# Expert weights split on two other engines in halves, a router worked partly in PSUM, and 1/std of x1 by a power on the Pool

### What does this kernel compute?

```python
# x: (8, 1024, 512)   adj: (8, 1024, 1024)   float32
def L0(x, adj, mean_rel, prec_rel, W):                 # W: (4, 128, 512)
    diff = (adj[..., None] - mean_rel) ** 2
    w = jnp.exp(-0.5 * diff / (1e-14 + prec_rel ** 2))
    w = w / jnp.sum(w, axis=-1, keepdims=True)         # over the 4 Gaussians
    ws = jnp.sum(w, axis=2)                            # (8, 1024, 4)
    return einsum('bknd,nod->bkno', ws[..., None] * x[:, :, None, :], W).reshape(8, 1024, 512)

def L1(x, adj, router_w, router_b, expert_w, gamma, beta):   # 4 experts of 512 x 512
    scores = x.mean(axis=1) @ router_w + router_b
    top1 = jnp.argmax(scores, axis=-1)                 # one expert for each batch
    out = adj @ (x @ expert_w[top1])
    # mean and variance of out over the batches of one expert, for each column
    y = (out - m) * rsqrt(var + 1e-5) * gamma[top1] + beta[top1]
    return relu(y)

x = layernorm(x + L0(x, adj, ...))                     # "x1"
x = layernorm(x + L1(x, adj, ...))
```

### Which lines change?

The high part of each expert is now made by ACT instead of the Pool, and high and low parts are made in halves, one half a step, in steps 1 to 8. Expert 0 is loaded ahead of the loop, and the last expert is loaded to another buffer. The score vector of the router and a copy of the index vector lie in PSUM; comparison and addition of the index are one DVE instruction, so that the router takes five small steps. The pair of ACT instructions (Ln, Exp) that made 1/std of x1 is gone; the Pool works it as a multiply-add and a power.

```diff
+        sc, sc_place = ps_s[0:1, 16:16 + E], ps_s[0:1, 24:24 + E]
...
-                    sp.wait_ge(dve_wlo, E)
+                    sp.wait_ge(dve_wlo, 2 * (E - 1))
...
+            load_expert(0)                       # ahead of turn_adj(0)
...
-                if n < E:
-                    sp.dma_start(expert_in[:, n, :]..., expert_w...[n]).then_inc(experts_landed[n], 16)
-                e = n - EXPERT_LAG - 2
-                if 0 <= e < E:
-                    sp.wait_ge(dve_wlo, e + 1)
+                if n in (0, 2, 4):
+                    load_expert(n // 2 + 1)
+                if n in (3, 5, 7, 9):
+                    e = (n - 3) // 2
+                    sp.wait_ge(dve_wlo, 2 * e + 2)
...
# Pool, norm_pair(p)
-                pool.wait_ge(act_rstd, p + 1)
+                pool.wait_ge(dve_mv, 2 * p + 2)
+                g.tensor_scalar(rstd[:, p % 2, :], y_mv[:, p % 2, :, 1], X1_SCALE ** -2, LN_EPS * (X_SCALE / X1_SCALE) ** 2,
+                                ALU.mult, ALU.add).then_inc(pool_var, 1)
+                pool.wait_ge(pool_var, p + 1)
+                g.tensor_tensor(rstd[:, p % 2, :], rstd[:, p % 2, :], minus_half[:], ALU.pow).then_inc(pool_rstd, 1)
...
# Pool, step n
-                e = n - EXPERT_LAG
-                if 0 <= e < E:
-                    pool.wait_ge(experts_landed[e], 16)
-                    g.tensor_scalar(planes(e)[:, 0, :], expert_in[:, e, :], W_SCALE, 1.0, ALU.mult,
-                                    ALU.mult).then_inc(pool_whi, 1)
...
# ACT, step n, behind its three squares
+                if 1 <= n <= 2 * E:
+                    e, part_ = expert_half(n - 1)
+                    act.wait_ge(experts_landed[e], 16)
+                    s.activation(planes(e)[:, 0, part_], expert_in(e)[:, part_], ACT.Copy, scale=W_SCALE).then_inc(act_whi, 1)
...
-                    s.activation(ln_var[:], y_mv[:, p % 2, :, 1], ACT.Ln, bias=eps_x1,
-                                 scale=X1_SCALE ** -2).then_inc(act_lnv, 1)
-                    act.wait_ge(act_lnv, p + 1)
-                    s.activation(rstd[:, p % 2, :], ln_var[:], ACT.Exp, scale=-0.5).then_inc(act_rstd, 1)
...
# DVE, route(n, k)
                 if k == 1:
-                    step = v.reduce_max(sc_max[:], sc[:], AX_X)
+                    step = v.reduce_max(sc_max[:], sc, AX_X)
                 if k == 2:
-                    step = v.tensor_scalar(sc[:], sc[:], sc_max[0:1, 0:1], float(E), ALU.is_lt, ALU.mult)
+                    step = v.scalar_tensor_tensor(out=sc_rank[:], in0=sc, scalar=sc_max[0:1, 0:1], in1=iota_f[:],
+                                                  op0=ALU.is_lt, op1=ALU.add)
                 if k == 3:
-                    step = v.tensor_tensor(sc[:], sc[:], iota_f[:], ALU.add)
-                if k == 4:
-                    step = v.tensor_reduce(sc_idx[:], sc[:], AX_X, ALU.min)
+                    step = v.tensor_reduce(sc_idx[:], sc_rank[:], AX_X, ALU.min)
...
-                    v.tensor_copy(sc_int[0:1, b % 2:b % 2 + 1], sc_idx[:])
-                    v.tensor_scalar(hot_row[:, b, :], iota_f[:], sc_idx[0:1, 0:1], None,
+                    v.tensor_scalar(sc_int[0:1, b % 2:b % 2 + 1], sc_idx[:], float(E), None, ALU.mult)
+                    v.tensor_scalar(hot_row[:, b, :], sc_place, sc_idx[0:1, 0:1], None,
                                     ALU.is_equal).then_inc(dve_route, 1)
...
# DVE, step n
-                e = n - EXPERT_LAG - 1
-                if 0 <= e < E:
-                    dve.wait_ge(pool_whi, e + 1)
-                    v.scalar_tensor_tensor(out=planes(e)[:, 1, :], in0=expert_in[:, e, :], scalar=W_SCALE, ...)
+                if 1 <= n <= 2 * E:
+                    e, part_ = expert_half(n - 1)
+                    dve.wait_ge(act_whi, n)
+                    v.scalar_tensor_tensor(out=planes(e)[:, 1, part_], in0=expert_in(e)[:, part_], scalar=W_SCALE, ...)
```

More of the change, by code:

```diff
@@ L35 @@
 RING = 6
-EXPERT_LAG = 2
 Z_LAG = 10
@@ L93, in gnn_program @@
         root_sq = sb("root_sq", [P, NK])
-        eps = sb("eps", [P, 4])
+        eps = sb("eps", [P, 3])
+        minus_half = sb("minus_half", [P, 2])
         wsum = sb("wsum", [P, 2, NK])
@@ L99, in gnn_program @@
         neg_mean = sb("neg_mean", [P, 2, 2])
-        ln_var = sb("ln_var", [P, 2])
         rstd = sb("rstd", [P, 2, 2])
@@ L112, in gnn_program @@
         sumT = sb("sumT", [P, C])
-        sc = sb("sc", [1, E])
+        sc_rank = sb("sc_rank", [1, E])
         sc_max = sb("sc_max", [1, 1])
@@ L129, in gnn_program @@
         b_bias = sb("b_bias", [P, NB, C])
-        eps_x1, eps_bn, eps_out, pad = (eps[:, k:k + 1] for k in range(4))
+        eps_bn, eps_out, pad = (eps[:, k:k + 1] for k in range(3))
         ps_t = ctx.enter_context(nc.psum_tensor("ps_t", [P, 2, 512], F32))
@@ L150, in gnn_program @@
         act_ln, act_rec, act_z, act_o = (sem(f"act_{k}") for k in ("ln", "rec", "z", "o"))
-        act_w0, act_lnv, act_rstd = sem("act_w0"), sem("act_lnv"), sem("act_rstd")
+        act_w0 = sem("act_w0")
         act_bn, act_relu, act_lnv2, act_rstd2, act_out = (sem(f"act_{k}") for k in ("bn", "relu", "lnv2", "rstd2", "out"))
@@ L159, in gnn_program @@
         dve_y2, dve_stat2, dve_mv2 = (sem(f"dve_{k}") for k in ("y2", "stat2", "mv2"))
-        pool_const, pool_whi, pool_nmr = sem("pool_const"), sem("pool_whi"), sem("pool_nmr")
+        act_whi, pool_const, pool_nmr = sem("act_whi"), sem("pool_const"), sem("pool_nmr")
+        pool_half, pool_var, pool_rstd = sem("pool_half"), sem("pool_var"), sem("pool_rstd")
         pool_as, pool_ah, pool_al = (sem(f"pool_{k}") for k in ("as", "ah", "al"))
@@ L209, in y_row @@
             return y_buf[i][t // G][:, t % G, :]
-        expert_in = flat(adjT[:, 1], "h t n").bitcast(F32).rearrange("p (e n) -> p e n", e=E)
+        early_in = flat(adjT[:, 1], "h t n").bitcast(F32).rearrange("p (e n) -> p e n", e=E)
+        late_in = flat(w_sel[:], "a c n").bitcast(F32)
         plane_buf = [flat(x1p[:, 1], "h t n").rearrange("p (e a n) -> p e a n", e=2, a=2),
@@ L216, in planes, with expert_in, expert_half @@
             return plane_buf[e // 2][:, e % 2]
+        def expert_in(e):
+            return early_in[:, e, :] if e < E - 1 else late_in
+        def expert_half(i):
+            return i // 2, slice(i % 2 * C * D // 2, (i % 2 + 1) * C * D // 2)
         w0_banks = [ps_z[:, 0, :], ps_z[:, 1, :], ps_o[:], ps_s[:]]
@@ L287, in turn_x, with load_expert @@
                                        flat(x_cut[:, m % 2], "h c n")).then_inc(x_turned[m % 2], 16)
+            def load_expert(e):
+                sp.dma_start(expert_in(e).rearrange("p (c k) -> p c k", c=C),
+                             expert_w.rearrange("e (c p) k -> e p c k", p=P)[e]).then_inc(experts_landed[e], 16)
             load_adj(0)
@@ L328, in _ @@
                     turn_x(n + 2)
-                if n < E:
-                    sp.dma_start(expert_in[:, n, :].rearrange("p (c k) -> p c k", c=C),
-                                 expert_w.rearrange("e (c p) k -> e p c k", p=P)[n]).then_inc(experts_landed[n], 16)
-                e = n - EXPERT_LAG - 2
-                if 0 <= e < E:
-                    sp.wait_ge(dve_wlo, e + 1)
+                if n in (0, 2, 4):
[3 more added lines that the diff above has]
+                    sp.wait_ge(dve_wlo, 2 * e + 2)
                     sp.dma_start(w_planes[e].rearrange("p a c k -> p a (c k)"), planes(e)).then_inc(planes_stored, 16)
@@ L432, in norm_pair @@
             def norm_pair(p):
-                pool.wait_ge(act_rstd, p + 1)
+                pool.wait_ge(pool_half, 1)
+                pool.wait_ge(dve_mv, 2 * p + 2)
[3 more added lines that the diff above has]
+                g.tensor_tensor(rstd[:, p % 2, :], rstd[:, p % 2, :], minus_half[:], ALU.pow).then_inc(pool_rstd, 1)
                 g.tensor_scalar(neg_mean[:, p % 2, :], y_mv[:, p % 2, :, 0], -1.0, 1.0, ALU.mult, ALU.mult).then_inc(pool_neg, 1)
                 pool.wait_ge(pool_neg, p + 1)
+                pool.wait_ge(pool_rstd, p + 1)
                 for m in (2 * p, 2 * p + 1):
@@ L449, in norm_pair @@
                     g.tensor_tensor(x1p[:, b % 2, 1, t, :], row, x1p[:, b % 2, 0, t, :], ALU.subtract).then_inc(pool_1l, 1)
+            g.memset(minus_half[:], -0.5).then_inc(pool_half, 1)
             g.memset(ident[:], 0.0).then_inc(pool_const, 1)
@@ L630, in _ @@
             v.memset(ones_h[:], 1.0)
-            v.memset(eps_x1, LN_EPS * (X_SCALE / X1_SCALE) ** 2)
             v.memset(eps_bn, BN_EPS)
@@ L658, in split_w0 @@
                 dve.wait_ge(pool_const, 3)
-                v.tensor_copy(iota_f[:], iota_i[:]).then_inc(dve_w0, 1)
+                v.tensor_scalar(iota_f[:], iota_i[:], 1.0 / E, None, ALU.mult).then_inc(dve_w0, 1)
+                dve.wait_ge(dve_w0, C)
+                v.tensor_scalar(sc_place, iota_i[:], 1.0 / E, None, ALU.mult).then_inc(dve_w0, 1)
             done = [0]
@@ L689, in route @@
                     dve.wait_ge(pe_score, b + 1)
```

(37 more changed lines are left out.)

### Where does the old version spend its time?

The page is one execution under the profiler, slowest core; times in us unless marked ns, Lnnn a source line. Parts: engine busy times, 40 slices in busy tenths (PEclk is TensorE's granted clock), DMA queues, the critical chain, the costliest instruction groups (busy, mean ns, idle before and its releaser), DMA issues.

```text
span 955.5 us, 12470 instructions
## 1 busy us (share of the span) xinstructions
PE 777.6 (81%) x3922; PEld 367.2 (38%) x3922; DVE 802.9 (84%) x1706; ACT 802.1 (84%) x845; POOL 613.7 (64%) x651
## 2 busy tenths in 40 slices
PE   1433459899899989998999899989998999967652
PEld 1111113344344434443444344434443444425542
DVE  1898887999999999999999999999999922139995
ACT  4977898899989989998999899989998711129997
POOL 6499989888878777887888788878886220000000
PEclk9966669999999999999999999989998999986775
DMA  7598886877777768876877697778775101798896
GB/s 214 140 275 218 241 207 166 217 183 194 200 200 201 189 185 201 202 182 176 221 189 198 160 241 193 178 181 216 189 174 132 35 1 35 285 343 338 294 378 231
DMA packets 262677, 191.18 MB, mean 200 GB/s; under 512 B 210002, under 2 KB 210258, under 8 KB 261074
## 3 DMA queue, kind: packets, MB, share of 16 engines
q1 hardware_dynamic: 262322, 190.38, 72.2%
q10 hardware_dynamic: 288, 0.00, 0.0%
HBM read 91.52 MB, written 48.50 MB: 147 GB/s over the span
## 4 chain that ended last, share of the span: by engine, by line
ACT 42%; DVE 25%; POOL 12%; issue 10%; PE 9%; DMA 1%; ACTq 0%; DVEq 0%; POOLq 0%; SPq 0%
DVE ps_t L772 10%; DVE wgt L740 9%; ACT wgt L500 9%; ACT wgt L506 8%; ACT ps_t L515 5%; PE ps_z L920 5%; ACT adj_in L500 3%; ACT ps_t L517 3%; DVE x_in L759 3%; POOL adj_cut L419 2%; ACT adjT L605 2%; PE ps_o L936 2%; PE ps_t L936 2%; POOL adj_in L414 2%; POOL x_turn L430 1%
## 5 line engine op out<-in xcount | busy, mean ns | idle before, releaser
L920 PE MATMUL ps_z<-adjT,x1p 128*128 128x512 f16 x1536 | 347.0, 383 | 0.0
L905 PE MATMUL ps_h<-w0T,x_turn 128*128 128x512 f16 x768 | 206.4, 426 | 101.0 <-DVE x_in L759 79.1
L772 DVE TENSOR_TENSOR ps_t<-ps_t,wgt 128x1024 f32<-128x1024 f32 x192 | 236.2, 1230 | 18.3 <-ACT ps_t L511 11.1
L740 DVE SCALAR_TENSOR_TENSOR wgt<-wgt,ps_t 128x1024 f32<-128x1024 f32 x192 | 225.0, 1216 | 22.2 <-ACT ps_t L517 22.2
L920 PEld LDWEIGHTS ps_z<-adjT,x1p 128*128 128x128 f16 x1536 | 150.9, 99 | 184.2 <-issue 9.2
L500 ACT ACTIVATE wgt<-adj_in,neg_mu 128x1024 f32<-128x1024 f32 x192 | 205.7, 1134 | 8.5 <-issue 6.3
L506 ACT ACTIVATE wgt<-wgt 128x3072 f32<-128x3072 f32 x64 | 176.2, 2754 | 0.0
L905 PEld LDWEIGHTS ps_h<-w0T,x_turn 128*128 128x128 f16 x768 | 78.1, 106 | 218.2 <-issue 125.4
L936 PE MATMUL ps_o<-zT,w_sel 128*128 128x512 f16 x684 | 157.0, 379 | 2.2 <-DMA w_sel<-w_planes 2.2
L419 POOL TENSOR_TENSOR adj_cut<-adj_in,adj_cut 128x1024 f16<-128x1024 f32 x64 | 136.4, 2132 | 5.4
L479 POOL TENSOR_TENSOR r_nmr<-r_mv,r_std 128x4 f32<-128x4 f32 x16 | 3.2, 199 | 167.0 <-ACT r_std L598 167.0
(11 more groups left out here) (162 smaller groups left out, 875.8 us busy)
## 6 DMA issues: line engine op xcount, KB each, us to landing
adj_in<-in_adj_dram SPq DMA_DIRECT2D x64, 512.0 KB, 3.9
x_in<-in_x_dram SPq DMA_DIRECT2D x64, 256.0 KB, 4.2
x_spill<-x_in SPq DMA_DIRECT2D x28, 512.0 KB, 3.3
out_spill<-o_stage SPq DMA_DIRECT2D x49, 256.0 KB, 3.0
w_sel<-w_planes SPq DMA_DIRECT2D x8, 1024.0 KB, 5.7
adjT<-x_spill SPq DMA_DIRECT2D x6, 1024.0 KB, 9.1
out_dram<-adjT SPq DMA_DIRECT2D x6, 1024.0 KB, 11.7
adjT<-in_L_gnn_expert_w_dram SPq DMA_DIRECT2D x4, 1024.0 KB, 6.2
```

The costliest lines, as they stand in the source:

```text
L740: v.scalar_tensor_tensor(out=wgt[:, m % 2, j, :], in0=wgt[:, m % 2, j, :], scalar=SUM_SCALE / W0_SCALE, in1=tot, op0=ALU.mult, op1=ALU.mul ...
L772: v.tensor_tensor(tot, tot, wgt[:, n % 2, j, :], ALU.add).then_inc(dve_tot, 1)
L905: last = te.matmul(ps_h[:, n % 2, :], xT[:, n % 2, left, c, :], w0T[:, right, c, :], start=(c + i == 0), stop=(c == C - 1 and i == 2))
L920: last = te.matmul(ps_z[:, u % 2, :], x1p[:, b % 2, left, t, k * P:(k + 1) * P], adjT[:, b % 2, right, t, half * HALF:(half + 1) * HALF], ...
```

### How long did it take before?

| | before |
|---|---|
| profiled execution | 957.29 us, span 955.5 us |
| PE busy | 777.6 us (81%) |
| DVE busy | 802.9 us (84%) |
| ACT busy | 802.1 us (84%) |
| Pool busy | 613.7 us (64%) |
| 48 to 72 us, busy of 24 | PE 9.33, DVE 22.31, ACT 18.42, Pool 22.22, granted clock 0.64 |
| 72 to 96 us, busy of 24 | PE 9.02, DVE 19.71, ACT 18.55, Pool 22.90, granted clock 0.64 |
| 240 to 480 us, busy of 240 | PE 226.81, DVE 228.83, ACT 228.99, Pool 191.16, granted clock 0.98 |
| Pool waits for `rstd` of ACT, 150 to 700 us | 66.4 us in 23 waits |
| PE waits for DVE's x_in, 150 to 700 us | 30.9 us in 24 waits |
| Pool's cut of one expert (128x2048) | 1.9 us, four of them |
| DVE's cut of one expert (128x2048) | 2.4 us, four of them |

### What happened to the run time?

Faster: a run takes 3.2% less time than it did.

The changed kernel takes 925.95 us (median of 4 runs, 924.84 to 928.54), against 958.74 us before on the same chip: the ratio formed over the runs is 0.9675, with a 95% interval of 0.9657 to 0.9692 (that of the two medians is 0.9658). By the medians the time falls by 32.8 us. The four executions of the changed kernel lie within 3.7 us, so a difference of medians is taken here as good to about 2 us.

What follows compares the result with a forecast made beforehand. The prediction took the ring between ACT and DVE to bound the kernel from about 150 to 700 us, PE close behind. Gains of 19, 12 and 8 us sum to 39 us; less a quarter, about 30 us: 929 us, range 917 to 945 us.

Steps and rivals of the forecast that it cites:

- the ring between DVE and ACT: Loop from about 150 to 700 us: sum on DVE, reciprocal on ACT, weighted row sums on DVE; both some 95% busy.
- the router: Seven batches on DVE's side: scores in PSUM and one instruction less save some 2.8 us each, 19 us.
- the missing Ln and Exp: ACT's instructions for x1: leaving them out saves about 0.45 us in each of some 27 pairs, 12 us.
- the experts: Steps 3 to 6: halves on ACT and DVE go largely into waits, steps fall towards 11 us, 8 us.
- the quarter taken off: Off the 39 us sum, since PE, 10.8 us busy a step against 10.9 us left, starts to bind; leaves about 30 us.
- The power on the Pool: Every pair: power takes several microseconds or DVE holds up Pool's small instructions, x1 late; part of 966 us case, slower 0.04.
- The early load of expert 0: Start of the loop: the earlier load delays the first tiles; part of the 966 us case, chance of slower 0.04.

### Why was the prediction right?

The forecast was 929 us with a range of 917 to 945 us; the measured time is 925.95 us, against 958.74 us before. It named the ring between DVE and ACT as the bound of the loop (sums on DVE, reciprocal on ACT, weighted row sums on DVE) and three gains, the router, the missing Ln and Exp, and the experts; the runs bear all of these out. The sizes were not all right, and that the total came within 3 us is in part luck. The three gains were forecast at 39 us, and the last tile started 33.1 us earlier; the quarter taken off for another reason covers the difference.

The main cause of the gain is the router. In the kernel before, one of eight steps lasted 13.98 us instead of 11.24 us, since three tiny DVE instructions (comparison, addition of the index, last comparison) on four numbers in SBUF waited for the Pool's passes over SBUF. With the router alone put back as it was, the changed kernel took 942.29 us, 16.3 us more. With six instructions but the scores and the last index vector in PSUM it took 926.64 us; with the five new instructions and all in SBUF, 935.0 us. So nearly all of the router's gain is that of the place. These timelines of DVE and the Pool in the kernel before show the wait:

```profile
440.93 0.77 DVE L697 TENSOR_SCALAR sc<-sc,sc_max 1x4 f32<-1x4 f32 x1
...
441.85 2.05 DVE L699 TENSOR_TENSOR sc<-sc,iota_f 1x4 f32<-1x4 f32 x1
...
444.73 0.57 DVE L706 TENSOR_SCALAR hot_row<-iota_f,sc_idx 1x4 f32<-1x4 f32 x1
```

```profile
440.64 1.04 POOL L417 TENSOR_SCALAR adj_cut<-adj_in 128x1024 f16<-128x1024 f32 x1
441.76 2.12 POOL L419 TENSOR_TENSOR adj_cut<-adj_in,adj_cut 128x1024 f16<-128x1024 f32 x1
...
444.67 0.62 POOL L428 TENSOR_SCALAR x_turn<-x_in 128x512 f16<-128x512 f32 x1
```

The addition starts 0.09 us behind the Pool's pass and ends with it, at 443.90 and 443.88 us; the two comparisons end with their passes as well, at 441.70 and 441.68 us and at 445.30 and 445.29 us. The Trainium skill, SBUF — State Buffer, section Who interferes with whom, states the rule: DVE and GpSimd share a port pair that is locked for a whole instruction, a DVE instruction with two SBUF inputs contends with a GpSimd instruction that reads SBUF, and so may a `tensor_scalar` from SBUF to SBUF. The traces agree: the addition took 2.05 us with both inputs in SBUF and 0.15 us with one of them in PSUM, the comparison of the scores 0.77 us from SBUF to SBUF and 0.21 us in PSUM, and the reduction, which the page counts as never contending, 0.14 us. The conversion of one number (1x1) from SBUF to SBUF took 0.13 us beside a Pool pass, so it did not wait either.

Point by point:

- **The router, forecast at 19 us: right.** The six full routing steps were 2.7 us shorter each and the first 1.6 us, 18.0 us in the loop. With the router alone put back, the last tile started 18.35 us later and the kernel took 16.3 us more.
- **Ln and Exp, forecast at 12 us: the mechanism was right, the size was not.** The term that was mis-sized is "saves about 0.45 us in each of some 27 pairs", read from lengths of 11.35 and 10.85 us. The steps are 11.24 and 10.96 us in ACT's timeline, so a pair is worth 0.29 us, 7.8 us in 27. The lengths had been read from starts of pieces of the chain, and a piece of the chain can begin behind the start of its instruction: 207.36 us in the chain is 207.25 us in ACT's timeline. ACT itself was relieved of 0.43 us, for its next long instruction starts 0.92 us behind the second half of the reciprocal instead of 1.35 us. But only the steps with the pair were set by ACT. Without it the ring with DVE sets the step, at 10.95 us, as it had done in every second step before: the reciprocal starts 0.02 us behind DVE's last sum (416.86 and 416.84 us). With Ln and Exp alone put back, the steps were 11.24 us again, the last tile 6.7 us later and the kernel 7.5 us slower (933.47 us).
- **The experts, forecast at 8 us: right where it was read, too small in all.** The steps to tiles 3 to 6, said to last 13 to 14.6 us, lasted 12.92, 11.91, 15.71 and 11.90 us; in the changed kernel each lasts 10.95 us, 8.6 us less in all, and at tile 9 it is 8.1 us ahead. With the experts alone put back it took 939.66 us, 13.7 us more. The forecast counted these steps only. It left out that the first adj product of PE waits for the Pool's eighth tile of x1, and that the Pool now also has four powers to do by then. In the kernel with only the experts put back, that tile was ready at 143.85 us, in the changed one at 132.55 us and before at 140.70 us. So the parts overlap: undone one by one they cost 18.35, 6.7 and 12.1 us at the last tile, 37.1 us in all, where the whole change was worth 33.1 us.
- **A quarter taken off because "PE starts to bind": wrong in its reason.** In the loop PE did not bind. From 240 to 480 us it was busy 234.56 of 240 us, and still waited eleven times for DVE's x, 5.2 us in all. The chain of the steps there runs through DVE and ACT alone. The loop paid 33.1 us of the 39 us forecast, and what is missing up to there is mostly the pair of Ln and Exp. Only behind the last tile were 4.2 us given back in the profiled execution.
- **What was given back there** is mostly PE's clock and one DMA. PE now finishes its earlier products sooner and waits longer for the Pool's last two tiles: 3.83 us against 1.58 us. Behind that wait the granted clock was 0.50 from 741 to 747 us, and before the change 0.50 from 775 to 778 us only; the first product takes 8.26 us against 7.03 us. Four products later PE waits 2.21 us for the expert matrix against 1.38 us, and the product behind takes 4.25 us against 2.76 us. That is 1.2 + 0.8 + 1.5 us, and 0.5 us come before the first wait ends, the power (0.70 us) on the Pool's path among it. With PE kept busy by transposes in the two waits the products took 5.34 and 2.75 us. That kernel took 923.3 us, which the noise does not tell apart from 925.95 us. The Trainium skill, TensorE: Matmul & The Clock Gate, section Part 1: The HAM clock gate, says that the array runs at 1.2 GHz when it has been idle and at 2.4 GHz when busy; both levels are seen here, as granted clocks of 0.50 and 1.00.
- **The power on the Pool, feared as the way to a slower kernel: a small price at one place.** It took 0.70 us for two numbers in each partition, 32 times, and the Pool still waited for DVE's statistics, 21.5 us from 150 to 650 us, where it had waited 61.9 us for ACT. Only ahead of the first adj product was x1 late for it: with Ln and Exp put back on ACT the eighth tile of x1 was ready at 127.96 us instead of 132.55 us, and that step was 2.0 us shorter. The early load of expert 0, feared too, made tile 0 0.6 us later, and at tile 2 the changed kernel was 0.2 us behind the kernel before.

### What carries over to other kernels?

A tiny DVE instruction between SBUF operands, in a loop in which GpSimd (the Pool) makes long passes over SBUF, can cost what is left of GpSimd's pass and not its own 0.15 us. Look at minimum, median and maximum of the small instructions too, and move a few words of scratch to PSUM.

Read the length of a step from the start times in one engine's timeline, at several steps, and not from pieces of the chain. Taking work off an engine is worth only what it takes to reach the next limit. ACT lost 0.43 us of work in each pair of steps, and the ring with DVE let 0.29 us through. The next gain in this loop lies in DVE's part of the ring.

When a loop gets faster, look behind it: an engine that waits longer there may lose its clock. Here some filler work in the wait gave the clock back.

### What did the runs show of the hardware that had not been expected?

- The contention goes both ways. Beside a DVE pass of 128x2048 with both inputs in SBUF (2.29 us), a Pool pass that otherwise takes 1.04 us took 3.15 us.
- A power of two numbers in each partition takes 0.70 us on the Pool, against 0.19 us for a multiply-add of the same size.
- 1.69 us of transposes, followed by 2.31 us without work, were enough to keep the clock for the next product (5.34 us), where a wait of 3.83 us in one piece lost it (8.26 us). The length of the wait alone does not decide: in the kernel before the change, a wait of 1.58 us was followed by a product of 7.03 us with the granted clock at 0.50 from 775 to 778 us, and one of 1.38 us by a product of full speed (2.76 us).
- The expert matrix's DMA landed in 6.54 us behind the last tile of the changed kernel and in 5.70 us before. With the transposes in place it had landed within 5.0 us. What makes the difference is open.
